# Prefix sums with a carry row in tiles of 127 keys, three graphs in flight, and graph 0 begun ahead of the adjacency

**Trace summary.** The page is one execution under the profiler, slowest core; times in us unless marked ns, Lnnn a source line. Parts: engine busy times, 40 slices in busy tenths (PEclk is TensorE's granted clock), DMA queues, the critical chain, the costliest instruction groups (busy, mean ns, idle before and its releaser), DMA issues.

```text
span 2359.0 us, 32149 instructions
## 1 busy us (share of the span) xinstructions
PE 2160.9 (92%) x9456; PEld 1619.9 (69%) x9456; DVE 1400.0 (59%) x2799; ACT 1343.1 (57%) x2172; POOL 606.8 (26%) x799
## 2 busy tenths in 40 slices
PE   4779999898999999999999999999999998999865
PEld 3548677685867768686776858677685867768554
DVE  5327465574756657475665847557584755747455
ACT  1345575646556564656656565665656666465643
POOL 1131403224041331404133140413314041331400
PEclk6889999999999999999999999999999999999987
DMA  4261534525254362525436152543615354261521
GB/s 156 92 204 51 185 122 146 180 95 184 92 177 147 127 198 85 179 98 183 147 124 201 69 181 106 183 152 114 205 69 180 110 174 165 103 214 59 182 72 45
DMA packets 210684, 327.61 MB, mean 139 GB/s; under 512 B 35603, under 2 KB 118291, under 8 KB 210581
## 3 DMA queue, kind: packets, MB, share of 16 engines
q1 hardware_dynamic: 177812, 225.69, 29.3%
q0 software_dynamic: 32768, 100.88, 12.7%
HBM read 175.31 MB, written 151.20 MB: 138 GB/s over the span
## 4 chain that ended last, share of the span: by engine, by line
PE 75%; DMA 12%; issue 4%; DVE 4%; ACT 3%; SPq 1%; POOL 1%; POOLq 0%; ACTq 0%; DVEq 0%
PE ps L713 12%; PE ps L640 10%; PE ps L645 8%; PE ps L662 7%; PE ps L619 5%; PE ps L621 5%; PE ps L620 5%; PE ps L673 4%; DMA got<-sums,split_i 3%; DMA resid<-act_rows 3%; PE ps L703 3%; PE ps L653 2%; DMA sums<-s_out 2%; DMA out_dram<-y 2%; PE ps L582 2%
## 5 line engine op out<-in xcount | busy, mean ns | idle before, releaser
L713 PE MATMUL ps<-h,p 128*128 128x259 f32 x2048 | 463.5, 384 | 6.9 <-ACT p L844 5.0
L713 PEld LDWEIGHTS ps<-h,p 128*128 128x128 f32 x2048 | 389.5, 191 | 84.6 <-issue 23.9
L490 POOL DMA_INDIRECT sorted_rows<-hrow,rank_i x128 | 154.5, 1207 | 939.0 <-DVE rank_i L989 815.7
L1059 DVE SCALAR_TENSOR_TENSOR p<-alpha,key_rest,beta 128x512 f32<-128x512 f32 x256 | 189.0, 749 | 249.5 <-PE ps L713 212.4
L640 PE MATMUL ps<-h_sorted,steps 128*128 128x512 f32 x512 | 253.8, 605 | 13.1 <-POOL steps L508 13.0
L796 ACT ACTIVATE s_out<-ps 128x512 f32<-128x512 f32 x256 | 152.0, 594 | 162.3 <-PE ps L645 153.8
L662 PE MATMUL ps<-post,w_sb 128*128 128x256 f32 x1024 | 234.0, 382 | 1.3 <-DVE post L1019 1.3
L662 PEld LDWEIGHTS ps<-post,w_sb 128*128 128x128 f32 x1024 | 194.9, 191 | 31.4 <-DVE post L1019 4.6
L645 PE MATMUL ps<-s_out,ident 128*128 128x512 f32 x448 | 215.6, 592 | 0.0
L508 POOL TENSOR_SCALAR steps<-tri,e_key 128x128 f32<-128x128 f32 x256 | 110.0, 437 | 400.2 <-PE ps L640 211.5
L619 PE MATMUL ps<-wf_hi,act_hi 128*128 128x512 f32 x512 | 205.9, 402 | 0.0
(11 more groups left out here) (144 smaller groups left out, 3784.0 us busy)
## 6 DMA issues: line engine op xcount, KB each, us to landing
sums<-s_out SPq DMA_DIRECT2D x256, 256.0 KB, 3.1
h_sorted<-sorted_rows SPq DMA_DIRECT2D x64, 513.0 KB, 5.7
act_rows<-act_f SPq DMA_DIRECT2D x128, 256.0 KB, 2.0
resid<-act_rows SPq DMA_DIRECT2D x64, 512.0 KB, 5.7
x_in<-x_dram SPq DMA_DIRECT2D x32, 512.0 KB, 5.2
y<-x_dram SPq DMA_DIRECT2D x32, 512.0 KB, 4.4
out_dram<-y SPq DMA_DIRECT2D x32, 512.0 KB, 5.6
adj_in<-adj_dram SPq DMA_DIRECT2D x8, 512.0 KB, 3.3
```

The source lines that it names most:

```text
L713: last = pe.matmul(ps[:, q, 0:H2 + 1], p[:, n % RING, block_of(q)], h2[:, j, 0:H2 + 1], start=(j == 0), stop=(j == NT - 1))
L1059: dve.scalar_tensor_tensor(p[:, n % RING, :], alpha[:, nodes(h)], key_rest[:, j:j + 1], beta[:, nodes(h)], ALU.add, ALU.max).then_inc(p_to ...
```

**Old kernel.**

| what | value |
| --- | --- |
| three runs | 2350.99, 2352.57, 2358.63 us |
| median | 2352.57 us |
| profiled execution: time, span | 2360.72 us, 2359.0 us |
| PE, DVE, ACT, POOL busy | 92%, 59%, 57%, 26% of the span |
| chain of waits: PE, DMA, issue, DVE, ACT | 75%, 12%, 4%, 4%, 3% |
| of it `preT` L640, `preC` L645 | 10%, 8% |
| share of DMA queues 1 and 0 | 29.3%, 12.7% |

**Computes.**

```python
def _gat(inp, adj_mask, W, a):
    h = inp @ W
    f1, f2 = h @ a[:F_, 0], h @ a[F_:, 0]
    e = leaky_relu(f1[:, :, None] + f2[:, None, :], 0.2)
    if adj_mask is not None:
        e = where(adj_mask[None] > 0, e, -9e15)
    return elu(softmax(e, axis=2) @ h)

out = relu(x @ mlp1_w + mlp1_b); residual = out          # 256 -> 512
out = elu(_gat(relu(out), None, W_fc, a_fc)) + residual   # no mask
out = relu(out @ mlp2_w + mlp2_b); residual = out        # 512 -> 256
out = elu(_gat(relu(out), adj, W_hand, a_hand)) + residual
return layernorm(x + relu(out))
```

**Modification.** Tiles have 127 keys and a 128th row, row 0, which carries the sum of the tile before: nine tiles instead of eight, 18 `preT` in place of 16, and no `preC`. ScalarE copies one row of each result into the next tile (`cr`). Result buffers in PSUM go from three to two. The rows that were spread by 24 matmuls are now turned by two transposes, written to DRAM and loaded back to all partitions (`srd`, `srl`, `abd`, `abl`). `hrow` and `act2_t` shrink to rings; the residual is loaded into `post` itself, one node tile is turned at a time (`tr`, `v`), and bank 7 is shared by `mlp2` and `res`. `ORDER` is new, with up to three graphs back. Graph 0 starts when the first weight and `x` are there; the other weights and the adjacency are handled at set places in its own steps.

```diff
+KP = 127
+NK = 9
 "PE":
-        mlp2:7:1 mlp1:4:0 h2:6:1 h2:7:1 mlp1:5:0 mlp1:6:0 lspr:0:1 res:1:1 mlp1:7:0 srow:0:1 krow:0:0 res:2:1
...
-        preC:2:0 preC:3:0 preT:4:0 den:0:0 preT:5:0 preC:4:0 preC:5:0 preT:6:0 preT:7:0 preC:6:0 preT:8:0 preC:7:0
+        preT:2:1 den:0:1 preT:3:1 lspr:0:2 preT:4:1 srow:0:2 preT:5:1 preT:6:1 mlp1:0:0 preT:7:1 preT:8:1 mlp1:1:0
+        preT:9:1 preT:10:1 mlp1:2:0 preT:11:1 preT:12:1 preT:13:1 preT:14:1 preT:15:1 preT:16:1 preT:17:1 mlp1:3:0
+        abt:0:2 xt:1:0 h:0:0 h:1:0 mlp1:4:0 mlp1:5:0 mlp1:6:0 mlp1:7:0 h:2:0 krow:0:0 krow:1:0 tr:0:1 frow:0:0 h:3:0
 # sync: hs, and the rows by way of DRAM
+                        sp.dma_start(h_sorted[:, n, :], sorted_dram[n * KP:n * KP + P, :])\
+                          .then_inc(sorted_loaded, 16)
+                        sp.dma_start(row_dram[0:2, :].rearrange("s (t n) -> (s t) n", n=P), rows_out[0:2 * NT, :])\
+                          .then_inc(ab_stored, 16)
+                        sp.dma_start(alpha_beta[:], row_dram[0:2, :].rearrange("(o s) n -> o (s n)", o=1)
+                                     .to_broadcast([P, 2 * N])).then_inc(ab_loaded, 16)
+                        sp.dma_start(seen_row[:], row_dram[2:3, :].to_broadcast([P, N]))\
+                          .then_inc(seen_loaded, 16)
 # tensor
-                        acc = ps[:, 4 + n % 3, :]
-                            pe.matmul(acc, steps[:, n % 4, :], h_sorted[:, k, 0:H], start=True, stop=(n < 2))\
-                            wait(pe, sums_read, T(16, n - 1, ahead))
-                            edge = P - 1 if m else 0
-                            pe.matmul(acc, ident[:, edge:edge + 1].to_broadcast([P, P]), s_out[:, (n - 2) % 4, :],
-                                      start=False, stop=True).then_inc(rest_done, 1)
+                        if n >= 2:
+                            wait(pe, sums_read, T(NP, n - 1, ahead))
+                            wait(pe, carry_put, T(NP - 2, n - 1, ahead))
+                        pe.matmul(ps[:, 4 + n % 2, :], steps[:, n % 3, :], h_sorted[:, k, 0:H], start=True, stop=True)\
+                          .then_inc(tri_done, 1)
-                        for t in range(NT):
-                            last = pe.matmul(ps[:, 2 + t // TH, block_of(t % TH)],
-                                             key_pos[:, t:t + 1].to_broadcast([P, P]), ident[:], start=True, stop=True)
-                        last.then_inc(seen_row_done, 1)
+                        pe.transpose(ps[0:NT, 2, 0:P], key_pos[:], ident[:]).then_inc(seen_row_done, 1)
+                    elif kind == "abt":
+                        wait(pe, cols_ready, T(1, 1, ahead))
+                        pe.transpose(ps[0:2 * NT, 2, 0:P], ab_cols[:], ident[:]).then_inc(ab_done, 1)
 # scalar
+                    elif kind == "cr":
+                        k, _ = tile_sum(n + 2)
+                        wait(act, tri_done, T(NP, 9 if n == 7 else n + 1, ahead))
+                        act.activation(h_sorted[0:1, k, 0:H], ps[0:1, 4 + n % 2, :], ACT.Copy).then_inc(carry_put, 1)
 # graph 0: one of the places where the prologue's work now stands (tensor)
+                        if n == NT - 1 and first(b, ahead):
+                            sum_w2()
+                            turn_adj()
```

More of the change, by code:

```diff
@@ L55 @@
[L55 to L59, removed]
+        low2e:3:3 low:5:2 e21:3:3 e22:3:3 ee:2:2 relu2:1:2 eee:2:2 hrow:6:1 act2n:0:2 hrow:7:1 low:6:2 scale:1:3
@@ L60 @@
+        part:6:2 part:7:2 relu2:0:1
         """,
     "DVE": """
[L62 to L70, removed]
+        v:3:2 add:3:3 var:1:3 comb:6:2 shift:1:3 max:4:2 max:5:2 v:4:2 comb:7:2 v:5:2 top:0:1 max:6:2 max:7:2 v:6:2
@@ L71 @@
+        msk:9:2 msk:10:2 topm:11:2 rsum:0:2 msk:11:2 topm:12:2 topm:13:2 msk:12:2 msk:13:2 ranki:0:0 topm:14:2
+        add:0:2 topm:15:2 msk:14:2 msk:15:2 add:1:2 var:0:2 v:1:1 rank:4:0 shift:0:2 rank:5:0 rank:6:0 max:3:1
+        rsum:1:2 rank:7:0 ranki:1:0 v:2:1 comb:5:1 add:2:2
         """,
@@ L189, in build @@
         over.end = area
[L190 to L200, removed]
+        h_sorted = over("h_sorted", [NK, HW], F32, 4)
+        steps = over("steps", [3, P], F32, 4)
+        s_out = over("s_out", [6, H], F32, 4)
         assert over.end <= sb.end
         area = sb.end
-        hrow = sb("hrow", [NT, HW], F32, 4)
+        post = sb("post", [2, KH, 2 * P], F32, 4)
         over = Map()
[L206 to L209, removed]
         over.end = area
@@ L234, in build @@
         act1_f = sb("act1_f", [2, BANK], F32, 4)
+        area = sb.end
         got = sb("got", [4, 2 * H], F32, 4)
[L236 to L239, removed]
+        seen_junk = sb("seen_junk", [N], U8, 1)
+        seen_row = sb("seen_row", [N], F32, 4)
+        act2_t = sb("act2_t", [KO, 2, 2 * P], F32, 4)
         act2 = sb("act2", [NT, O], F32, 4)
         h2 = sb("h2", [NT, O + 4], F32, 4)
-        alpha = sb("alpha", [N], F32, 4)
-        beta = sb("beta", [N], F32, 4)
+        alpha_beta = sb("alpha_beta", [2, N], F32, 4)
+        over.end = area
+        adj_in = over("adj_in", [NT, N], I32, 4)
+        over.end = area
+        adj_f = over("adj_f", [NT, N], F32, 4)
+        w1_stage = over("w1_stage", [KI, H], F32, 4)
+        wf_stage = over("wf_stage", [KH, H], F32, 4)
+        assert over.end <= sb.end
+        rows_out = sb("rows_out", [P], F32, 4)
         p = sb("p", [RING, BANK], F32, 4)
@@ L337, in here, with first @@
             return not isinstance(b, int) or 0 <= b + ahead < NB
+        def first(b, ahead):
+            return isinstance(b, int) and b + ahead == 0
         def wait(eng, signal, value):
@@ new lines, in load_wf @@
+            def load_wf():
+                sp.dma_start(wf_stage[:], wf.rearrange("(k p) f -> p k f", p=P)).then_inc(wf_loaded, 16)
+                a_row = af.rearrange("(s f) c -> (c s) f", s=2)
+                a2_row = ah.rearrange("(s f) c -> c (s f)", s=2)
+                for s in range(2):
+                    sp.dma_start(a_rows[:, s, :], a_row[s:s + 1, :].to_broadcast([P, H])).then_inc(a_loaded, 16)
+                sp.dma_start(a2_rows[:], a2_row[0:1, :].to_broadcast([P, 2 * O])).then_inc(a_loaded, 16)
@@ new lines, in load_rest @@
+            def load_rest():
+                sp.dma_start(w2_sb[:], w2.rearrange("(k p) f -> p k f", p=P)).then_inc(w_loaded, 16)
+                sp.dma_start(wh_sb[:, :, 0:O], wh.rearrange("(k p) f -> p k f", p=P)).then_inc(w_loaded, 16)
+                for t in range(NT):
+                    sp.dma_start(adj_in[:, t, :], adj[block_of(t), :]).then_inc(adj_loaded, 16)
+                sp.wait_ge(zeroed, 9)
+                sp.wait_ge(tables_set, 11)
+                sp.dma_start(sums_dram[0:1, H:2 * H], u2[0:1, 0, :]).then_inc(row0_stored, 16)
+                sp.dma_start(sums_dram[NK * KP:NK * KP + 1, 0:H], u2[0:1, 0, :]).then_inc(row0_stored, 16)
+                sp.dma_start(sorted_dram[0:1, :], hrow[0:1, 0, :]).then_inc(row0_stored, 16)
+                sp.dma_start(sorted_dram[N + 1:NK * KP + 1, :], hrow[0:NK * KP - N, 0, :]).then_inc(row0_stored, 16)
@@ L417, in iteration @@
                         sp.dma_start(x_in[:], x_v[g, n]).then_inc(x_loaded[n], 16)
+                        if first(b, ahead):
+                            (load_wf, load_rest)[n]()
                     elif kind == "act":
@@ L521, in iteration @@
                             wait(pool, split_ready, T(1, 1, ahead))
-                            for i in range(4):
-                                wait(pool, s_stored[i], T(64, 64, ahead))
-                        wait(pool, r_ready, T(8, n - 3, ahead))
+                            if first(b, ahead):
+                                pool.wait_ge(adj_turned, 16)
+                            for i in range(6):
+                                wait(pool, s_stored[i], T(48, 48, ahead))
+                        wait(pool, tr_done, T(8, n - 3, ahead))
                         pool.sem_inc(waited_pool)
@@ L566, in iteration @@
                         if n == 0:
-                            wait(pe, part_ready, T(8, 8, ahead - 2))
+                            wait(pe, part_ready, T(8, 8, ahead - 1 - LEAP))
+                            wait(pe, f1_ready, T(1, 0, ahead))
                         else:
@@ L575, in iteration @@
                         f = n % 4
+                        if n == 0 and first(b, ahead):
+                            pe.wait_ge(w1_ready, 1)
                         if f == 0:
@@ L587, in iteration @@
                     elif kind == "krow":
+                        if n == 0 and first(b, ahead):
+                            pe.wait_ge(v1_ready, 1)
                         if n == 0:
@@ L597, in iteration @@
                     elif kind == "frow":
+                        if first(b, ahead):
+                            pe.wait_ge(pair_ready, 1)
                         wait(pe, key_rows_read, T(2, 2, ahead))
@@ L603, in iteration @@
                     elif kind == "turn":
```

(156 more changed lines are left out.)

481 lines of the change are left out of this document (235 added, 246 removed).

**Outcome.** The changed kernel took 5076.74 us (median of four runs, 5069.30 to 5084.69) against 2353.65 us before: 2.157 times as long, with a 95% interval of 2.151 to 2.162. The profiled execution took 5069.93 us, its span is 5068.2 us.

The account below looks back on a forecast made before the run. The prediction took TensorE to bound the kernel and summed 2353 - 244 (TensorE work) - 25 (early start) + 40 (what comes back) = 2124 us. It forecast 2122 us, between 2075 and 2172 us.

Parts of the forecast that it names:

- Work taken off TensorE there shortens the graph: Steady stretch of 140 us, about one graph: TensorE, busy 134.8 us, sets the time, so less work there shortens it.
- The rival that was named: Carry series unfilled, both DRAM row trips exposed on TensorE: 21.6 us a graph, ending near 2430 us; little chance, slower 0.03.
- the carry series: TensorE's carry work over 18 tiles: waits for ScalarE's copies partly filled by first-layer matmuls; 2.5 us a graph, shared banks included.
- The saving of 15.2 us of TensorE a graph: TensorE, each graph: 12.0 us of carry matmuls and 5.3 us of spreads removed, 2.1 us added; 244 us over 16.
- The price for what comes back: ScalarE's sum and carry copies, 1.17 us against 0.86 us of matmul per tile: 2.5 us a graph, 40 us in all.
- The early start: Graph 0's first TensorE work, at 44.8 us, starts early, adjacency put into the sorted-row wait: some 25 us saved.
- the third graph in flight: Last stretch, 99 us with 51 us of TensorE: stays bound by latency, neither shortened nor lengthened much.
- that ring of waits: A follow-up's theory: scatter, sorted load, carry series, store, gather set 142 us a graph; up to 8 us a graph less.

**Why the prediction was wrong.**

It forecast 2122 us, between 2075 and 2172 us, from 2353 us before; the kernel took 5076.74 us.

- **Main cause: a store of 127 partitions runs on one DMA engine.** A carry row in each tile leaves 127 rows to store. In the changed kernel a store of sums, 18 of them a graph, held the queue for 9.99 us (median) where it had held it for 0.32 us. While nothing else ran the DMA share was 0.07, about one engine of 16, and the trace has exactly one packet under way for 25.5 of 27 us. With the stores cut into 112 and 15 partitions, and nothing else touched, the kernel took 2556.16 us; with the store of the denominators cut in the same way, 2364.25 us. The kernel before, with its store of 128 rows cut into 127 and 1, took 4605.91 us instead of 2355.61 us; cut into 124 and 4 it took 2699.58 us. That settles it from both sides: the shape alone brings the loss into the old kernel, and its repair takes it out of the new one. The Trainium skill, page "DMA: Bandwidth & Descriptors", section "Why a DMA increments its semaphore by 16 and not by 1", says that a DMA is split over the largest number of engines, up to 16, that divides the slowest dimension of both sides, and names 127 partitions as a case of one engine. The traces agree: 10 us for 127 partitions and 2.4 us for a store in 124 and 4, whose larger piece would go to four engines by that rule; 112 and 15 would go to 16 and 15, and together their issues took about 0.86 us (two of 0.428 us median).
- **The step that failed.** "Work taken off TensorE there shortens the graph, as long as no new wait takes its place": the condition was tested for ScalarE and for the rows through DRAM only. The store had been 2% of the chain before, landed in 3.1 us, and was taken to stay so since its bytes hardly change. The new shape, `s_out[1:P]`, stood in the changed kernel, and no term of the sum priced it: the runs put 2712.5 of the 2723.1 us on these stores and the small one of the denominators. The rival that was named, the carry series unfilled and the rows by way of DRAM exposed on TensorE, was not the cause. With only 112 rows a store, so that no store is slow, TensorE's waits from 400 to 2100 us name no load of rows; the nearest is the 10.7 us that it waited for `ab_cols`, the input of the transpose ahead of one trip. VectorE did wait for the load of the other row, `seen_row`, 140.9 us in those 1700 us, 12 times 11.7 us.
- **The low clock came with the stall.** While the queue is held, TensorE idles, and its granted clock is 0.50, the lower level of 1.2 GHz, in the 27 us in which it does nothing; over the run it was 0.685 against 0.948. The clock follows the stall here and does not cause it: with both stores cut in two, and nothing done to the clock, it was 0.92.
- **The saving of 15.2 us of TensorE a graph was given back.** With 112 rows stored in one issue, so that no store is slow and none is extra, the kernel took 2352.83 us, ratio 0.9989 (0.9964 to 1.0015). A graph takes 139.4 us there and took 138.4 us before (the spacing of the step that turns the keys, over the last 12 graphs: from 410.7 to 2083.4 us, and before from 516.2 to 2177.4 us). By the stretch from 400 to 2100 us TensorE's busy time fell from 132.4 to 124.8 us a graph, 7.6 us and not 15.2, and its idle time rose from 6.0 to 14.6 us. The same matmuls take longer in it: the three groups of the projection `h` went from 610.0 to 668.8 us over the run, 3.7 us a graph, under a granted clock of about 0.92 in the stretches that hold them, where it was 1.00 before. The price for what comes back, 2.5 us a graph, was mis-sized: 8.6 us of added idle time and 7.6 us of busy time not saved come to 16.2 us.
- **The carry series was part of that, as argued.** Its idle time on TensorE is 91.8 us in that kernel against 13.1 us before, 4.9 us more a graph, where the prediction put 2.5 us on it and the shared banks. But ScalarE's carry copies are only one cause, with 35.1 us; GpSimd's weighted triangles (`steps`), which were not in the sum, are the largest, with 52.0 us. Their ring went from four buffers to three in the same change; no run separates that.
- **The early start came true and was worth nothing in the end.** The prediction took 25 us off for it and said that the third graph in flight changes the last stretch little. The first matmul of graph 0 stood at 8.0 us instead of 44.8 us, and with 112 rows a store graph 0 had its keys turned at 67.1 us instead of 99.0 us. But its first product of the second attention came at 273.4 us instead of 236.0 us: the way of one graph is longer. The same shows at the end: from the turning of the last graph's keys to the end the kernel needs 265 us, where it needed 180 us. Between the first and the last turning it is 62 us ahead (2018 against 2080 us), since the first graphs now follow each other more closely; with the 32 us of the start that is 94 us, and the 85 us at the end take nearly all of it.

What stays open is how the 8.6 us of added idle time a graph divide between the new order and the smaller rings and buffers. Moving the last two scatters ahead of the layer norm's root took 8 us out of the way of one transfer and 16 to 21 us off the whole run, so that ring of waits alone is not it; the rest was not taken apart.

**What to carry to other kernels.**

When a change alters how many partitions a transfer has, price that transfer again, even if its bytes stay: read its issue time and landing, and compare the DMA share of a quiet stretch with one sixteenth. If a tile must have an odd number of rows, store it in two pieces whose counts have a divisor near 16; 112 and 15 cost 0.86 us of issue where 127 cost 10 us. And a saving on the busiest engine counts only if what feeds it in order keeps its slack: here 15 us of matmul a graph came back as 8.6 us of short waits, the longest of them 1 to 4 us, and as matmuls under a lower clock.

**What the hardware showed that I had not expected.**

- A slow store holds the queue for its neighbours. A store of 128 partitions behind it took 9.81 us to issue instead of about 0.4 us.
- Small is not harmless. The denominators, 8.9 KB in runs of 8 bytes from 127 partitions, cost 12 us a graph: their packets took 12.29 us instead of 0.79 us in two pieces, and the four issues behind them 13.65 us instead of 1.79 us.
- A store on a few engines is not hidden by being short on the mean. With 124 and 4 partitions the DMA share from 1000 to 1600 us was 0.36, below the 0.45 of before, and the kernel was 14.7% slower.
- GpSimd's scaling of a 128 x 128 triangle took 0.37 us in one stretch of the kernel with both stores in two pieces and 1.0 to 1.5 us in another, in which VectorE ran its reductions over the adjacency and indirect loads were issued between. These rows are from GpSimd's timeline; the cause was not tried.

```profile
1182.18 0.37 POOL L563 TENSOR_SCALAR steps<-tri,e_key 128x128 f32<-128x128 f32 x1 [1.87 <-PE ps L710]
...
1194.70 2.49 POOL L563 TENSOR_SCALAR steps<-tri,e_key 128x128 f32<-128x128 f32 x2
```
